# First and last steps of an attention and expert-FFN kernel: x loaded first, weight splits spread over steps, shared-expert products placed between the last steps

**Trace summary.** The page is one execution under the profiler, slowest core; times in us unless marked ns, Lnnn a source line. Parts: engine busy times, 40 slices in busy tenths (PEclk is TensorE's granted clock), DMA queues, the critical chain, the costliest instruction groups (busy, mean ns, idle before and its releaser), DMA issues.

```text
span 843.4 us, 17884 instructions
## 1 busy us (share of the span) xinstructions
PE 807.7 (96%) x6366; PEld 683.5 (81%) x6367; DVE 477.8 (57%) x1022; ACT 421.9 (50%) x1172; POOL 445.1 (53%) x533
## 2 busy tenths in 40 slices
PE   7699999999999999999999999999799998999994
PEld 6588888888888888888888888888689987788873
DVE  3585656656555655655555565666756543555552
ACT  4554555555555545545455455555534232456551
POOL 1467556565655656555665655664400531466663
PEclk8999999999999999999999999999889999899998
DMA  8820000000000000000000000000043222922111
GB/s 283 261 65 19 2 19 2 18 0 18 18 0 18 0 18 16 2 18 0 18 0 18 18 0 0 2 2 2 1 192 146 70 68 91 377 35 36 32 17 17
DMA packets 18521, 40.39 MB, mean 48 GB/s; under 512 B 2380, under 2 KB 13908, under 8 KB 17460
## 3 DMA queue, kind: packets, MB, share of 16 engines
q1 hardware_dynamic: 14946, 36.03, 12.7%
q0 software_dynamic: 3184, 3.30, 2.4%
q10 hardware_dynamic: 354, 0.58, 0.3%
HBM read 32.06 MB, written 8.16 MB: 48 GB/s over the span
## 4 chain that ended last, share of the span: by engine, by line
PE 85%; DVE 7%; ACT 4%; DMA 2%; issue 1%; POOL 1%; SPq 0%; DVEq 0%; POOLq 0%; ACTq 0%
PE ps L577 10%; PE ps L682 10%; PE ps L564 10%; PE ps L660 8%; PE ps L644 7%; PE ps L831 7%; PE ps L556 6%; PE ps L672 6%; PE ps L746 5%; PE ps L781 4%; PE ps L842 4%; PE ps L583 4%; ACT probs L916 1%; DVE nmax L1143 1%; PE ps L569 1%
## 5 line engine op out<-in xcount | busy, mean ns | idle before, releaser
L480 POOL TENSOR_TENSOR probs<-probs,rinv 100x722 f32<-100x722 f32 x128 | 178.0, 1391 | 140.1 <-DVE rinv L1148 140.1
L1143 DVE TENSOR_REDUCE nmax<-ps 100x2 f32<-100x722 f32 x128 | 116.1, 907 | 123.2 <-PE ps L644 123.1
L916 ACT ACTIVATE probs<-ps,nmax 100x361 f32<-100x361 f32 x256 | 142.1, 563 | 60.5 <-DVE nmax L1143 60.5
L885 ACT ACTIVATE v_sb<-ps 121x512 f32<-121x512 f32 x96 | 57.2, 597 | 181.2 <-PE ps L583 181.2
L682 PE MATMUL ps<-ident,probs 100*121 100x100 f32 x768 | 106.7, 275 | 1.0 <-POOL probs L480 0.9
L682 PEld LDWEIGHTS ps<-ident,probs 100*121 100x121 f32 x768 | 92.3, 186 | 9.5 <-POOL probs L480 1.6
L1159 DVE COPY pT<-ps 121x600 f32<-121x600 f32 x128 | 98.0, 766 | 0.9 <-PE ps L682 0.9
L465 POOL TENSOR_TENSOR q_hi<-q_raw,one 128x100 fp32r<-128x100 f32 x128 | 46.0, 360 | 98.4 <-ACT q_raw L880 98.2
L556 PEld LDWEIGHTS ps<-xnT,wq_sb 128*128 128x128 f32 x512 | 74.7, 192 | 18.4 <-DVE kT_lo L1115 8.7
L556 PE MATMUL ps<-xnT,wq_sb 128*128 (+1 forms) x512 | 77.8, 275 | 7.3 <-DVE kT_lo L1115 6.5
L528 POOL TENSOR_TENSOR w_up_lo<-w_ex,w_up_hi 128x1408 fp32r<-128x1408 f32 x16 | 53.1, 3321 | 55.9 <-DMA out<-x_sb 27.1
(11 more groups left out here) (173 smaller groups left out, 1938.8 us busy)
## 6 DMA issues: line engine op xcount, KB each, us to landing
w_ex<-experts SPq DMA_DIRECT2D x7, 2176.0 KB, 12.9
y_raw<-ylay SPq DMA_DIRECT2D x15, 364.0 KB, 3.1
xs_dram<-zeros SPq DMA_DIRECT2D x1, 2838.0 KB, 18.5
w_sh<-experts SPq DMA_DIRECT2D x1, 2176.0 KB, 8.6
xs<-xs_dram SPq DMA_DIRECT2D x16, 129.0 KB, 2.2
out<-x_sb SPq DMA_DIRECT2D x4, 400.0 KB
x_sb<-x SPq DMA_DIRECT2D x3, 400.0 KB
w_sh<-wkv SPq DMA_DIRECT2D x2, 512.0 KB, 8.3
```

The costliest lines, as they stand in the source:

```text
L480: pool.tensor_tensor(probs[:, buf, :, 0:LKV], probs[:, buf, :, 0:LKV], rinv[:, buf, :].unsqueeze(2).broadcast_to([LQ, 2, LKV]), ALU.mult). ...
L916: last = act.activation(probs[:, buf, h, 0:LKV], ps_s[:LQ, h, 0:LKV], ACT.Exp, bias=nmax[:, buf, h:h + 1], scale=1.0, accum_out=rsum[:, bu ...
L1143: dve.tensor_reduce(nmax[:, buf, :], ps_s[:LQ, :, 0:LKV], AX.X, ALU.max, negate=True).then_inc(nmax_ready, 1)
```

**Timings so far.**

| | before |
|---|---|
| median of 3 runs | 847.25 us (845.0 to 848.21) |
| profiled execution | 845.19 us |
| span of its profile | 843.4 us |
| PE busy | 807.7 us (96%) |
| DVE / ACT / POOL busy | 477.8 / 421.9 / 445.1 us |
| mean granted TensorE clock | 0.981 |
| share of PE in the chain that ended last | 85% |

**Reference program.**

```
x: (16, 100, 256)   ctx: (16, 361, 192)   16 heads of 64
xn = layernorm(x)
q = xn @ Wq;  k, v = ctx @ Wkv
x = x + softmax(q k^T / 8) v @ Wproj + bproj
h = layernorm(x)
top-1 of 7 experts by sigmoid(h @ router.T + bias), p its probability
swiglu(h, w1, w2, w3) = silu(h @ w1.T) * (h @ w3.T) @ w2.T     (inner size 704)
x = x + 0.5 / (0.5 + p) * swiglu(h, shared) + p / (0.5 + p) * swiglu(h, expert)
```

**Modification.**

- Loads: x of the first two batches goes first in SyncE's queue (it was second in ScalarE's); K's weights come in pieces of 256, 256 and 512 columns, and the array has V's half in front of K's.
- Before step 0: DVE takes the moments of x ahead of the context's lo parts, and normalises x ahead of V's lo parts. PE does the first K as soon as the hi parts are there, the transposes of x between, and only one of the V units; two more units, and the finish of all three, come behind the scores of step 0. V now has a third bank and one unit fewer in the slots of step 1. Warm-up matmuls go from 11 to 9.
- Splits: K's weights in four pieces (before step 0, steps 0, 1 and 3), V's in two (before step 0, step 2), Wproj's in three (steps 2 to 7) in place of two (steps 1 and 2); the statistics of x move from steps 3 to 7 to steps 4 to 11. The load of the shared weights waits for the sixth split.
- End of attention: the shared weights lie in blocks of 128 columns (gate and up side by side) and are split in parts of 256, 512 and 640 columns of each half, and the down part, at steps 124, 125, 127 and the drain. PE runs the first three shared products after steps 127, 128 and 129 (they were two, after 128 and 129), one of them in other banks. Choosing experts for 14 batches moves to steps 121 and 123.

```diff
-V_BANKS = (7, 5)
+V_BANKS = (7, 4, 5)
+V_FIRST = len(V_BANKS)
 KQ_BANKS = (6, 3)
 K_FIRST = AHEAD * 128
 Q_AT = 384
-WARM_UP = 11
+WARM_UP = 9
+K_COLS = (slice(0, 256), slice(256, 512), slice(512, 768), slice(768, HD))
+V_COLS = (slice(0, 512), slice(512, HD))
+WP_GROUPS = (slice(0, 2), slice(2, 4), slice(4, PAIRS))
+WP_STEP = (2, 4, 6)
...
-WS_AT = (0, W13, CC * W13, WROW)
+WS_AT = (0, 256, 768, W13)
...
+            if static(b) and b == 0 and g < 7:
+                return (0, g) if 3 <= g < 6 else (1, 0) if g == 6 else (0, None)
+            if static(b) and b == 1 and g == 0:
+                return 1, 1
...
+        def gate_bank(c, m):
+            return (6, 0, 2, 0, 2, 6)[m] if static(c) and c == 0 else 2 * (m % 2)
...
-            sp.dma_start(w_raw[:, 0, :, 0:K_FIRST], wkv[:, 0, :, 0:K_FIRST]).then_inc(ld_wk[0], 16)
+            sp.dma_start(x_sb[:, 0:2, :], x_in[:, 0:2, :]).then_inc(ld_x[0], 16)
+            sp.dma_start(w_raw[:, KEY, :, K_COLS[0]], wkv[:, KEY, :, K_COLS[0]]).then_inc(ld_wk[0], 16)
+            sp.dma_start(ident[:], eye).then_inc(ld_id, 16)
+            sp.dma_start(w_raw[:, VALUE, :, V_COLS[0]], wkv[:, VALUE, :, V_COLS[0]]).then_inc(ld_wv[0], 16)
             sp.dma_start(wq_sb[:, :, 0:K_FIRST], wq_in[:, :, 0:K_FIRST]).then_inc(ld_wq[0], 16)
-            sp.dma_start(ident[:], eye).then_inc(ld_id, 16)
-            sp.dma_start(w_raw[:, 1, :, 0:512], wkv[:, 1, :, 0:512]).then_inc(ld_wv[0], 16)
-            sp.dma_start(w_raw[:, 0, :, K_FIRST:HD], wkv[:, 0, :, K_FIRST:HD]).then_inc(ld_wk[1], 16)
+            sp.dma_start(w_raw[:, KEY, :, K_COLS[1]], wkv[:, KEY, :, K_COLS[1]]).then_inc(ld_wk[1], 16)
             sp.dma_start(wq_sb[:, :, K_FIRST:HD], wq_in[:, :, K_FIRST:HD]).then_inc(ld_wq[1], 16)
-            sp.dma_start(w_raw[:, 1, :, 512:HD], wkv[:, 1, :, 512:HD]).then_inc(ld_wv[1], 16)
+            sp.dma_start(w_raw[:, KEY, :, 512:HD], wkv[:, KEY, :, 512:HD]).then_inc(ld_wk[2], 16)
+            sp.dma_start(w_raw[:, VALUE, :, V_COLS[1]], wkv[:, VALUE, :, V_COLS[1]]).then_inc(ld_wv[1], 16)
...
-            sp.wait_ge(w_split, 4)
+            sp.wait_ge(w_split, 6)
...
+            def first_k(w, a, y, start=False):
+                for g in range(AHEAD):
+                    pe.matmul(kq_banks[g][:, 0:LKE], w[:, KEY, a, g * 128:(g + 1) * 128], y[:, 0, 0:LKE], start=start, stop=False)
+            pe.wait_ge(y_rounded, 1)
+            pe.wait_ge(w_rounded, 1)
+            first_k(w_hi, 0, ya_hi, start=True)
             pe.wait_ge(y_split, 1)
-            pe.wait_ge(w_split, 1)
-            for g in range(AHEAD):
-                project_k(g, 0, kq_banks[g])
-            for g in range(AHEAD):
-                finish_k(g, 0, kq_banks[g], halves[g])
+            first_k(w_hi, 0, ya_lo)
             pe.wait_ge(ld_id, 16)
             pe.wait_ge(xn_ready, 2)
@@ -605,16 +630,26 @@
                     last = pe.transpose(ps_y[:, (2 * k + b) * LQ:(2 * k + b + 1) * LQ], xn[:, b, k * 128:(k + 1) * 128], ident[:LQ, :LQ])
             last.then_inc(xt_ready, 2)
+            pe.wait_ge(w_split, 1)
+            first_k(w_lo, 0, ya_hi)
+            first_k(w_lo, 1, yb_hh)
+            for g in range(AHEAD):
+                finish_k(g, 0, kq_banks[g], halves[g])
             pe.wait_ge(ld_wq[0], 16)
             pe.wait_ge(xnT_ready, 2)
             for g in range(AHEAD):
                 project_q(0, g, kq_banks[g]).then_inc(kq_in_psum, 1)
             pe.wait_ge(w_split, 2)
-            for i in range(2):
-                project_v(i, 0, v_banks[i])
-            for i in range(2):
-                finish_v(i, 0, v_banks[i], halves[i])
+            project_v(0, 0, v_banks[0])
+            def rest_of_first_v():
+                for i in range(1, V_FIRST):
+                    project_v(i, 0, v_banks[i])
+                for i in range(V_FIRST):
+                    finish_v(i, 0, v_banks[i], halves[i % 2])
...
+                if static(it) and n == 0:
+                    rest_of_first_v()
...
+                    if static(it) and n in (0, 2, 4):
+                        pe.wait_ge(w_split, (3, 4, 6)[n // 2])
...
+                if u == PER - 1:
+                    pe.wait_ge(v_ready, VU * B)
+                    pe.wait_ge(wsh_ready, 1)
+                    shared_up(0, 0)
                 if u == PER:
-                    pe.wait_ge(wsh_ready, CC)
-                    shared_up(0, 0)
+                    pe.wait_ge(wsh_ready, 2)
+                    shared_up(0, 1)
                 if u == PER + 1:
-                    shared_up(0, 1)
+                    pe.wait_ge(h_raw_ready, 1)
+                    pe.wait_ge(x1n_ready, B - 1)
+                    transpose_x(1).then_inc(xt_ready, 1)
+                    shared_up(0, 2)
...
-            act.dma_start(x_sb[:, 0:2, :], x.rearrange("b q c -> q b c")[:, 0:2, :]).then_inc(ld_x[0], 16)
...
+                if static(it) and n == 0:
+                    act.wait_ge(ld_wk[2], 16)
+                    w_round(KEY, K_COLS[2])
+                if static(it) and n == 1:
+                    v_copy(1, 0, ps[:, V_BANKS[0], :])
+                if static(it) and n == 2:
+                    for i in range(1, V_FIRST):
+                        v_copy(i + 1, i, ps[:, V_BANKS[i], :])
                 if u % 2 == 1 and past(n, 1) and steps_left(it, u, 2):
                     act.wait_ge(pv_ready, groups_before(it, u, 1))
                     act.activation(o_hi[:].rearrange("p i q -> p (i q)"), ps_o[:, 0:2 * LQ], ACT.Copy).then_inc(o_hi_ready, 1)
+                if static(it) and n == STEPS - 3:
+                    round_shared(1)
...
+                if static(it) and n == 1:
                     act.wait_ge(ld_wv[1], 16)
-                    w_round(1, slice(512, HD))
-                if static(it) and 1 <= n < 3:
-                    groups = slice(4 * n - 4, 4 * n)
+                    w_round(VALUE, V_COLS[1])
+                if static(it) and n == 3:
+                    w_round(KEY, K_COLS[3])
+                if static(it) and n in WP_STEP:
+                    groups = WP_GROUPS[WP_STEP.index(n)]
                     act.wait_ge(ld_wp, 16)
                     act.activation(wp_hi[:, groups], wp_raw[:, groups], ACT.Copy).then_inc(wp_hi_ready, 1)
-                if static(it) and STEPS - AHEAD <= n < STEPS - AHEAD + CC + 1:
-                    round_shared(n - (STEPS - AHEAD))
-                if g == PAIRS - 1 and steps_left(it, u):
+                if static(it) and n == STEPS - 4:
+                    round_shared(0)
...
-            dve.wait_ge(y_rounded, 1)
-            dve.tensor_tensor(ya_lo[:, 0, :], y_raw[:, 0, 0, :], ya_hi[:, 0, :].bitcast(F32), ALU.subtract)
-            dve.tensor_tensor(yb_ll[:, 0, :], y_raw[:, 0, 1, :], yb_hh[:, 0, :].bitcast(F32), ALU.subtract).then_inc(y_split, 1)
-            w_rest(0, 0, slice(0, K_FIRST))
             dve.wait_ge(ld_x[0], 16)
             moments(*GROUPS[0])
             dve.wait_ge(stat_ready, 1)
             variance(0)
-            w_rest(1, 1, slice(0, 512))
+            dve.wait_ge(y_rounded, 1)
+            dve.tensor_tensor(ya_lo[:, 0, :], y_raw[:, 0, 0, :], ya_hi[:, 0, :].bitcast(F32), ALU.subtract)
+            dve.tensor_tensor(yb_ll[:, 0, :], y_raw[:, 0, 1, :], yb_hh[:, 0, :].bitcast(F32), ALU.subtract).then_inc(y_split, 1)
+            w_rest(0, KEY, K_COLS[0])
             dve.wait_ge(rstd_ready, 1)
             for b in range(2):
                 normalise(b, b, xn_ready)
+            w_rest(1, VALUE, V_COLS[0])
...
+                if static(it) and n < 2:
+                    w_rest(2 + n, KEY, K_COLS[1 + n])
+                if static(it) and n == 2:
+                    w_rest(4, VALUE, V_COLS[1])
+                if static(it) and it > 0:
+                    meanwhile(u)
...
-                if static(it) and n == 0:
-                    w_rest(3, 1, slice(512, HD))
-                if static(it) and it == 0 and 1 <= u < 3:
-                    groups = slice(4 * u - 4, 4 * u)
-                    dve.wait_ge(wp_hi_ready, u)
+                if static(it) and n == 3:
+                    w_rest(5, KEY, K_COLS[3])
+                if static(it) and n - 1 in WP_STEP:
+                    groups = WP_GROUPS[WP_STEP.index(n - 1)]
+                    dve.wait_ge(wp_hi_ready, n // 2)
                     dve.tensor_tensor(wp_lo[:, groups], wp_raw[:, groups], wp_hi[:, groups].bitcast(F32), ALU.subtract).then_inc(wp_ready, 1)
...
+            def meanwhile(u):
                 if u in (5, 7):
                     split_x(u // 2 - 2)
-                if u == PER - AHEAD - 2:
+                if u == PAIRS + 1:
+                    largest(0, KNOWN)
+                if u == PAIRS + 3:
                     choose(0, KNOWN)
+                if u == PER - 3:
+                    rest_of_shared(0)
+                if u == PER - 1:
+                    rest_of_shared(1)
+                if u == PER:
+                    rest_of_shared(2)
...
```

(131 more changed lines are left out.)

53 lines of the change are left out of this document (24 added, 29 removed).

**Predicted.** TensorE was taken as the bound in the steady steps, with gains only at the start and the end of attention: 5 + 1.5 + 3.5 + 3 - 1 = 12 us less, so 835 us, range 828 to 843 us.

**Effect.**

| | before | after |
|---|---|---|
| median | 847.07 us (4 runs, 845.0 to 848.21) | 831.77 us (4 runs, 831.53 to 831.96) |
| profiled execution | 845.19 us | 831.96 us |
| span of its profile | 843.4 us | 830.2 us |

What follows compares the result with a forecast made beforehand.

Steps and rivals of the forecast that it cites:

- The bound: Steady steps in the middle: TensorE bounds them and the change touches nothing there.
- The start, 5 us of idle time and 1.5 us of clock: From 10 to 40 us: x put ahead and splits cut smaller and later win back 5 us idle, 1.5 us clock.
- x stood behind V's split: Before step 0: V's lo part of 0.69 us is on the chain ahead of the normalised x.
- The end, 3.5 us of idle time and 3 us of clock, less 1 us for more and smaller splits: End of attention: shared products from step 127 fill part of 4.67 us idle; 3.5 us, and 3 us of clock.
- the cost of 1 us for more and smaller splits: More, smaller instructions and a later last row of x1, behind one more shared product, cost about 1 us.
- The clock: TensorE's clock falls after idle time; 1.5 us expected back at the start, 3 us at the end of attention.
- The other side: First K waits, clock drops before step 0, shared splits at steps 124 to 127 delay maxima: 850 us; slower 0.05.

**Why the prediction was right, and where its steps were off.**

The prediction was 835 us with a range of 828 to 843 us; 831.77 us was measured, 15.3 us less than before where 12 us were forecast. The main cause: splits of weights, which DVE and ACT do once, no longer stand in their queues ahead of what TensorE waits for, and the lower clock of TensorE that followed such waits before step 0 and in the drain went with them. Shared products in the gap of the drain are a smaller part, 3.2 us of the 9.65 us that the traces gain behind step 119. The changes at the end of attention, made alone, took 837.31 us against 846.49 us, 9.2 us less; those at the start, made alone, took 840.1 us against 847.13 us, 7.0 us less.

**The bound.** That steps in the middle would not move held: from step 9 to step 119 the lead stayed at 3.95 to 3.96 us in the two profiles.

**The start, 5 us of idle time and 1.5 us of clock.** The sum of 6.5 us agrees with 7.0 us, in part by luck, as two errors in it went against each other. Both terms were mis-sized. In three traces of kernels with the old start and three with the new one, TensorE's idle time up to step 10 fell by 2.4 us on the mean and not by 5 us, and what the clock at 0.50 cost it ahead of step 10 fell by 3.3 us and not by 1.5 us. The rows of the one trace that the prediction read had one low stretch of the clock there (3.0 us lost), where two others had two and three (5.6 and 8.9 us). In the profiled pair alone the clock gave nothing back: 3.0 us were lost before step 0, and 3.1 us in step 4 after. That x stood behind V's split was right: with only that order put back into the changed kernel it took 837.27 us, 5.5 us more, since x came 2.91 us later and the clock was then at 0.50 from 12 to 18 us. What was missing is the price of the splits put later: the prediction took it that smaller pieces in later steps stop holding things up. In step 3 ACT rounded K's last columns behind V's copy, DVE waited 3.36 us for that with Wproj's lo part and the next maximum behind it, TensorE was idle for 3.21 us, and the clock at 0.50 followed: in windows of 2 us from 34 to 42 us it was 0.56, 0.50, 0.50 and 0.73, which cost about 3.1 us of TensorE's busy time. With that rounding moved ahead of V's copy and nothing else changed the kernel took 826.08 us, 5.7 us less than the changed kernel. The lead of 13.28 us that the maximum of step 3 had in the profiled pair is no measure of the start: at step 9 it was 3.95 us, and 5.05 us of the difference are this rounding, while most of the other 4.3 us are work of TensorE that now comes after step 3 (3.2 us more busy time from step 3 to step 9 at the same clock). The Trainium skill says, on its page "PSUM — Partial Sum Buffer", section "Engine vs sequencer instructions", that the queues of ScalarE, VectorE and GpSimd are strict FIFOs; the trace agrees, as Wproj's rounded part was ready at 27.4 us and its lo part began at 34.11 us, behind a split that waited.

**The end, 3.5 us of idle time and 3 us of clock, less 1 us for more and smaller splits.** The 5.5 us were 9.2 us. The idle time and the clock came back: TensorE was idle for 6.29 us from 560 to 630 us before and for 1.86 us from 560 to 620 us after, and the low clock from 608 to 618 us before, which cost 4.4 us of its busy time in that profile, is gone. Four products of zeros put into that idle time of the kernel before, with no work moved, gave 2.4 us by the medians (844.04 us against 846.49 us); against two traces with the old drain, 2.45 and 3.67 us. The step that missed is the cost of 1 us for more and smaller splits: moving them gained. The DVE timeline of the kernel before in step 126 and 127:

```profile
602.89 1.84 DVE L1222 TENSOR_TENSOR w_lo<-w_sh,w_hi 128x1408 fp32r<-128x1408 f32 x1 [0.43 <-ACT w_hi L899]
604.66 0.81 DVE L1096 TENSOR_SCALAR hT<-x_sb,mv,rstd 100x256 f32<-100x256 f32 x1
605.39 0.90 DVE L1143 TENSOR_REDUCE nmax<-ps 100x2 f32<-100x722 f32 x1
```

The scores of step 127 were done at 602.5 us and their maximum began at 605.39 us, behind a split of 1.84 us and a normalisation. After the change the split of the second part stands behind that maximum:

```profile
597.09 0.91 DVE L1210 TENSOR_REDUCE nmax<-ps 100x2 f32<-100x722 f32 x1
597.91 1.22 DVE L1291 TENSOR_TENSOR w_lo<-w_sh,w_hi 128x1024 fp32r<-128x1024 f32 x1
```

From the maximum of step 126 to that of step 127 it took 5.94 us before and 2.97 us after; 3 of the 4.3 us that steps 119 to 127 gained are in this one. Another 1.1 us lie between steps 124 and 125 (5.58 us before, 4.47 us after), where DVE chose experts ahead of the maximum before; what either is worth was not tried by itself. With the shared products put back to a later place and the splits left where the change has them, the kernel took 834.49 us, only about 2.4 us more than the changed one, and the clock held. So of the 9.65 us that the traces gain behind step 119, about 6.5 us (4.34 up to step 127 and 2.14 behind it) need only the splits and small operations at their new places, and 3.2 us need the products in the gap.

**The clock.** That a clock at 0.50 follows idle time of TensorE was seen at each place: before step 0 (2.3 us idle ahead of the transposes, 0.83 from 12 to 14 us and then 0.50), after step 127 (0.00 us busy from 606 to 608 us, then 0.50 for about 10 us) and newly in step 4. With the shared products put later it did not follow two waits of 1.18 us and 1.05 us with other work between them. Elsewhere it did follow waits of about that length: with only the changes at the end of attention made, so with the old start, TensorE waited 1.00, 0.44 and 0.93 us between 20.5 and 25.4 us, and 0.50 followed from 25.6 to 32.4 us. The Trainium skill, page "TensorE: Matmul & The Clock Gate", section "What's actually happening", states that "the default state is throttled, and activity releases the throttle"; the four products of zeros agree with it, as the clock stayed at 1.00 with them and fell to 0.50 without.

**The other side.** None of the ways in which it would have been slower came about in full. A later load of K's weights did not hold up the first K, which began at 7.81 us against 8.45 us before. A delay by late splits did come, in step 4 and not in steps 124 to 127.

What stays open: why the low clock in the drain lasts about 10 us in one trace and about 7 us in another, why one and the same start has one, two or three stretches of low clock (which goes with step 119 at 567.25, 569.24 and 570.26 us), and how much of the start is due to the order of the loads, to the first K products ahead of their lo parts or to the three V units in place of two; none of these was tried by itself.

**What to carry to other kernels.**

When one-time work is spread over the slots of a pipeline, look in each engine's queue for what waits behind the piece and for what the piece itself waits for: a rounding of about 0.9 us behind a copy that came late cost 5.7 us more than the same rounding ahead of that copy. Price an idle gap of TensorE together with the clock that follows it, since in the drain the clock alone was worth 2.4 us. Where the start of a kernel varies from run to run, measure leads from a step to a later one within each trace, not from time 0, and see that the same work lies ahead of the mark in both kernels.

**What the runs showed of the hardware that was not expected.**

The same DVE subtraction of 128x256 elements took 0.43 us in the changed kernel and 1.00 us with the rounding moved, and the one of 64x256 took 0.42 and 1.10 us. In the second case GpSimd was at work on two-input operations just then:

```profile
29.07 1.39 POOL L502 TENSOR_TENSOR probs<-probs,rinv 100x722 f32<-100x722 f32 x1
30.54 1.03 POOL L470 TENSOR_TENSOR yb_ll<-y_raw,yb_hh 128x364 fp32r<-128x364 f32 x1
```

The Trainium skill names this on the page "SBUF — State Buffer", section "Summary: rules for kernel authors": where DVE has two SBUF inputs and GpSimd reads SBUF, the second to issue waits for the first. The durations here agree in kind; that this is the cause was not tried by itself. The piece that went into the free slot of DVE took 2.1 us there in place of 0.85 us.

A product of zeros of 256 columns took 0.48 us after step 127 (1.92 us for four), but 0.69 us in the warm-up before the first K (7.62 us for eleven), although the windows give the clock as 1.00 in both. In the trace of the kernel before the warm-up products start every 0.85 us from 2.20 to 6.46 us and every 0.43 us from there on, and the clock's first record is at 6.5 us. The products after step 127, at a recorded 1.00, also start 0.43 to 0.46 us apart. So the first ones most likely ran at the low clock, and ahead of 6.5 us the 1.00 of the windows is the lack of a record and not a measured clock.
